# Cross-attention: order of the two score passes in the slot behind a batch of contexts

### What is the reference?

```python
q = lora_linear(x, Wq, Aq, Bq)          # (4, 512, 1024) -> 32 heads of 32
k = lora_linear(ctx, Wk, Ak, Bk)        # (4, 1601, 1024) -> 8 key heads of 32
v = lora_linear(ctx, Wv, Av, Bv)
scores = einsum('bhqd,bhtd->bhqt', q, repeat(k, 4)) / sqrt(32)
attn = softmax(scores, axis=-1)
context = einsum('bhqt,bhtd->bhqd', attn, repeat(v, 4))
out = x + lora_linear(context, Wo, Ao, Bo)
```

### What was edited?

In the slot behind each batch (slots 3, 6, 9 and 12), the slot's first pair is made ahead of its second-pass scores; elsewhere the order stays. The amount of work on every engine is the same.

```diff
 CONTEXTS = {5: (0, 1, 2, 3), 8: (4, 5, 6), 11: (7, 8, 9), NT + 2: (10, 11, 12)}
 BLOCKS = {8: ((None, 0),), NT + 2: ((0, None), (1, None), (None, 12), (2, None))}
+BATCH_SLOTS = {at % NT for at in (*CONTEXTS, *BLOCKS)}
...
+                    behind_batch = (t - 1) % NT in BATCH_SLOTS
+                    if behind_batch:
+                        for p in ahead[:1]:
+                            first_scores(p)
                     second_scores(n, t, 0)
                     if t % 2:
                         second_scores(n, t, 1)
-                    for p in ahead[:1]:
-                        first_scores(p)
+                    if not behind_batch:
+                        for p in ahead[:1]:
+                            first_scores(p)
                     for k, u in O_AT.get((n, t), ()):
                         o_product(u, k)
                     if t % 2 == 0:
                         second_scores(n, t, 1)
                     for p in ahead[1:]:
                         first_scores(p)
```

### Where does the old version spend its time?

One profiled execution on the slowest core, in us unless ns is written; L12 is line 12 of the kernel. 1 busy time (PEld: TensorE's weight loads), 2 busy tenths in 40 slices (PEclk: granted clock), 3 DMA queues, 4 the chain that ended last, 5 costly groups with the idle time before them and its releaser, 6 DMA issues.

```text
span 335.2 us, 6048 instructions; the slowest of 8 cores (330.4 to 335.2 us)
## 1 busy us (share of the span) xinstructions
PE 309.5 (92%) x2404; PEld 233.1 (70%) x2404; DVE 202.0 (60%) x273; ACT 193.7 (58%) x368; POOL 137.4 (41%) x106
## 2 busy tenths in 40 slices
PE   2979989999969999999999999999999999899996
PEld 2969978999959987565566566565665655566674
DVE  1569892406927997676675857758667664530053
ACT  3375772427711136685784766866867856955620
POOL 2000531011500113574576386475465745836610
PEclk9999999999997999999999999999999999999999
DMA  6998969997093000493791981972985806935833
GB/s 146 277 319 211 258 194 242 250 258 214 3 211 71 0 0 2 84 195 97 133 212 28 171 188 34 191 166 55 174 238 125 160 0 128 197 119 98 154 125 127
DMA packets 22635, 49.07 MB, mean 146 GB/s; under 512 B 2768, under 2 KB 12496, under 8 KB 22608
## 3 DMA queue, kind: packets, MB, share of 16 engines
q1 hardware_dynamic: 18000, 31.92, 35.9%
q0 software_dynamic: 4608, 16.78, 26.9%
HBM read 23.82 MB, written 3.15 MB: 80 GB/s over the span
## 4 chain that ended last, share of the span: by engine, by line
PE 72%; DMA 9%; DVE 8%; ACT 3%; issue 3%; POOL 2%; SPq 1%; ACTq 0%; POOLq 0%
PE bank L964 15%; PE bank L950 15%; PE first L937 14%; PE first L997 7%; DMA wq_raw<-in_wq 5%; PE bank L859 5%; DVE part_max L715 4%; PE bank L849 4%; PE bank L978 4%; PE first L859 3%; PE bank L861 2%; DMA k_stack<-keys 2%; POOL chunk L425 2%; PE first L849 2%; DMA ctx_raw<-in_ctxT 2%
## 5 line engine op out<-in xcount | busy, mean ns | idle before, releaser
L715 DVE TENSOR_REDUCE part_max<-first 128x1 f32<-128x804 f32 x128 | 121.6, 982 | 33.3 <-PE first L937 32.4
L596 ACT ACTIVATE probs<-bank 128x512 f32<-128x512 f32 (+1 forms) x208 | 112.9, 597 | 38.6 <-PE bank L950 35.9
L937 PE MATMUL first<-k_stack,q_stack 96*128 96x402 f32 x256 | 69.4, 360 | 10.1 <-DVE part_max L715 6.2
L950 PE MATMUL bank<-q_stack,k_stack 128*128 128x512 f32 (+1 forms) x208 | 75.0, 418 | 1.2 <-ACT probs L596 1.2
L451 POOL TENSOR_TENSOR run_sum<-probs 128x1024 f32<-128x1024 f32 x24 | 59.6, 2485 | 35.7 <-ACT probs L596 23.7
L937 PEld LDWEIGHTS first<-k_stack,q_stack 96*128 96x128 f32 x256 | 45.1, 191 | 26.1 <-DVE part_max L715 13.8
L964 PE MATMUL bank<-probs,values 128*32 128x256 f32 (+1 forms) x832 | 51.5, 383 | 0.0
L950 PEld LDWEIGHTS bank<-q_stack,k_stack 128*128 128x128 f32 (+1 forms) x208 | 37.1, 185 | 20.6 <-issue 10.3
L449 POOL DMA_DIRECT2D run_sum<-probs x32 | 28.0, 876 | 41.0 <-DMA run_sum<-probs 27.6
L964 PEld LDWEIGHTS bank<-probs,values 128*32 128x32 f32 (+1 forms) x832 | 23.7, 109 | 22.2 <-ACT probs L596 8.1
L418 POOL TENSOR_TENSOR values<-v_parts 128x256 f32<-128x256 f32 (+1 forms) x13 | 9.6, 735 | 65.2 <-ACT v_parts L536 65.2
(11 more groups left out here) (85 smaller groups left out, 333.5 us busy)
## 6 DMA issues: line engine op xcount, KB each, us to landing
run_sum<-probs POOLq DMA_DIRECT2D x32, 512.0 KB, 5.3
k_stack<-keys SPq DMA_DIRECT2D x24, 201.0 KB, 4.4
wq_raw<-in_wq SPq DMA_DIRECT2D x7, 512.0 KB, 9.6
ctx_raw<-in_ctxT SPq DMA_DIRECT2D x16, 192.0 KB, 8.0
q_stack<-q_scr SPq DMA_DIRECT2D x24, 128.0 KB, 3.9
wo_raw<-in_wo SPq DMA_DIRECT2D x5, 512.0 KB, 5.2
wq_raw<-in_wkv SPq DMA_DIRECT2D x8, 256.0 KB, 5.0
ctx_raw<-in_ctxT SPq DMA_DIRECT2D x16, 128.0 KB, 4.9
```

What stands on the lines that cost most here:

```text
L596: nc.scalar.activation(probs[0:rows, t, h * BANK:(h + 1) * BANK], second[j % NSB][0:rows, :], ACT.Exp, scale=SCALE).then_inc(exp_done, 1)
L715: nc.vector.tensor_reduce(part_max[:, u, half:half + 1], first[:, 2 * half:2 * half + 2, 0:CH], AX.XY, ALU.max).then_inc(first_read, 1)
L937: last = nc.tensor.matmul(first[:, c, 0:CH], q_stack[n % NS][0:S3, u * P:(u + 1) * P], k_stack[n % NS][0:S3, c * CH:(c + 1) * CH], start=T ...
L950: nc.tensor.matmul(second[j % NSB][0:rows_of(kt), :], k_stack[n % NS][:, kt * P:kt * P + rows_of(kt)], q_stack[n % NS][:, h * BANK:(h + 1) ...
```

### What were the times without the change?

| what | value |
|---|---|
| time, median of 3 runs | 334.48 us |
| time of the profiled execution | 337.33 us |
| its span on the slowest core (cores: 330.4 to 335.2) | 335.2 us |
| TensorE matmul busy | 309.5 us (92%) |
| VectorE busy | 202.0 us (60%) |
| ScalarE busy | 193.7 us (58%) |
| GpSimd busy | 137.4 us (41%) |
| granted TensorE clock, share of full speed, by core | 0.993 to 1.000 |

### What happened to the run time?

Change in run time: -0.67%.

Side by side the kernel takes 333.19 us with the change and 335.05 us without, medians of 12 runs each; the ratio is 0.9933, 95% interval [0.991, 0.9955], so the change is worth about 0.0067 x 335.05 = 2.2 us, with an interval of 1.5 to 3.0 us. The gain is clear of the noise, but small. The profiled execution of the kernel after took 333.49 us, its span is 331.4 us on the slowest core (core 1; the rows of before are of core 7).

The account below looks back on a forecast made before the run. TensorE, busy for 92% of the span, was taken to bound the kernel where the change acts. The slots' -0.35 us a head over 6.6 heads gave -2.3 us, a little more in head 0: 332.0 us, range 329.0 to 335.0 us.

Parts of the forecast that it names:

- Slot 9: In slot 9 of a head, VectorE's first maximum starts about 0.58 us earlier, ending the third pair's 0.49 us wait: -0.5 us.
- Slot 6: Maxima start about 0.25 us earlier; the fourth pair's weight load, in slot 8, gains as much: -0.25 us.
- Slot 3: No gain: ahead of VectorE's first maximum stands a transpose that waited 2.81 us for ScalarE's copy of the contexts.
- Slot 12: ScalarE limits from here; the pair in front delays its eight exponentials (4.01 us) by at most 0.45 us: +0.4 us.
- The sum: All four slots together: -0.35 us a head, over 6.6 heads touched, -2.3 us.
- The bonus forecast for head 0: In head 0, where slot 3 has no transpose, a little more gain; no size given.
- GpSimd's sums: They start from exponentials a little later, but seem to have about 1 us left before the denominators.

### Why was the prediction right, and where its sizes were off?

The main cause: putting the pair (two blocks of first-pass scores, whose maximum VectorE takes) in front lets VectorE start its maxima earlier, so that TensorE's next pairs wait less. The stretch from one batch of contexts (products of probabilities and values) to the next became shorter in slots 6 to 8 (3.65 to 3.43 us, seven times, -1.6 us) and 9 to 11 (3.82 to 3.42 us, six times, -2.5 us). About half of that is given back in slots 12 to 2 (3.90 to 4.24 us, six times, +1.9 us), where ScalarE's exponentials start later. The measured ratio 0.9933 [0.991, 0.9955] is 2.2 us; the loop between the first and the last batch and the start of head 0 give 2.1 us. The prediction, made from 334.48 us, was 332.0 us, 2.5 us less; the 333.19 us measured stand beside 335.05 us for the kernel before, run side by side.

- Slot 9: the prediction took 0.5 us off. VectorE had been idle for 1.40 us there and TensorE's matmuls waited 0.49 us, ahead of the slot's third pair, for the first maximum. That wait went away, in slot 9 of every head, and the third pair came 0.48 us earlier in its slot (1.72 for 2.20 us); the maximum itself came 0.48 us earlier (0.67 for 1.15 us into the slot), not 0.58 us as forecast. But the stretch gave only 0.41 us: a wait for an exponential (0.22 us ahead of one weight load) appeared behind it. With slot 9's pair alone in front the kernel took 333.39 us, ratio 0.9933 [0.9907, 0.9959], as much as the whole change.
- Slot 6: only one second-pass product stands ahead of the pair here, so 0.25 us was predicted, by way of the fourth pair, whose weight load waits for VectorE; 0.22 us was measured. That load came 0.22 us earlier in its stretch (2.63 for 2.85 us). Its own wait only shrank from 0.35 to 0.27 us, since the work ahead of it came earlier as well: how long a wait lasts was not the measure of the gain.
- Slot 3: forecast to gain nothing, because VectorE takes its list in order and a transpose that waits for ScalarE's copy of the contexts stands ahead of the maximum. The stretch stayed at 3.83 us, the maximum following the transpose at once: VectorE sat idle for 2.81 us ahead of the transpose and took the maximum, whose pair was made in that time, only behind it. With the transpose moved behind the first maximum the stretch fell to 3.51 us and the kernel took 331.52 us, ratio 0.9847 [0.9784, 0.9911]. The Trainium skill says of the queues of ScalarE, VectorE and GpSimd that they are strictly first in, first out ("PSUM — Partial Sum Buffer", section "Engine vs sequencer instructions"). The trace of this slot agrees.
- Slot 12: forecast to lose 0.4 us, as eight exponentials in a row are the limit there and start later by at most 0.45 us. They started 0.36 us later (0.99 for 0.63 us into the slot), and the stretch lost 0.34 us. With slot 12's pair alone in front the kernel was slower, ratio 1.0049 [1.0016, 1.0082]; with slots 3, 6 and 9 alone it took 332.34 us, ratio 0.9896 [0.9849, 0.9943]; and with the exponentials of slots 12 to 2 made over half their columns the loss was gone (3.60 us with the pair in front, 3.66 us without). The wait belongs to ScalarE, not to the order of TensorE's work.
- The sum was nearer than its terms, and that is luck: slots 9 and 12 were both sized too large (0.5 for 0.41, 0.4 for 0.34 us) and both counted 6.6 times where they come six times; the errors have opposite signs. A head is 23.5 us long and not 20.5 us, as the prediction said, and the batch behind slot 2 takes 3.16 us and not 1.5 to 2 us; no term used either length. The bonus forecast for head 0, where slot 3 has no transpose, is 0.1 us (8.20 to 8.09 us up to the first batch); it appears in every kernel with slot 3's pair in front and in none without it.
- GpSimd's sums, forecast to have about 1 us left before the denominators, cost nothing: the batch behind slot 2, which holds the denominators that need the last of them, takes 3.16 us before and after. But the room was less than forecast and shrank: the tightest of these sums, over all heads and cores, ended 0.4 us before the weight loads of its denominators in the kernel before, and 0.1 us in the kernel after.

### What carries over to other kernels?

When an engine serves two others in turn, ask in every place separately which of the two it will wait for next, and hand that one its work first; the same order was worth -0.41 us in one slot and +0.34 us in another of the same loop, and leaving out the second took 3.9 instead of 2.0 us off the loop. Shares of busy time hide this: ScalarE, busy for 58% of the span, is the limit in slots 12 to 2, where exponentials of half the columns took the stretch from 4.24 to 3.60 us. The Trainium skill ("Perfetto Trace Analysis", section "Optimization Strategy") says that the most contended engine can change between regimes of a kernel. The runs here agree, inside a single head of 23.5 us. Before taking an earlier start for a gain, look whether the engine's own list has something else ahead of it.

### What did the runs show of the hardware?

Back to back, eight exponentials of 512 columns took 4.01 us, 0.50 us each, and six of 256 columns 1.99 us, 0.33 us each, small gaps included: halving the columns saved about a third of the time, not half. TensorE's weight loads stood idle for 0.41 us behind every batch, in all 31 places of every core of the kernels before and after, whichever work came first there (a second-pass product before, a pair after), also where the profile shows nothing that they waited for; what causes this was not tried.
